# A graph network's last transition rewritten as one software pipeline, with earlier loads, a wider router and a finer weight split

## The diff under test

- The last transition has no stages any more. In step s, TensorE makes the last product of chunk s, the transposes of chunk s-5 and the router's product of chunk s-6, and VectorE and ScalarE go through steps in the same way. The layer-norm scale is formed for two chunks at a time. All of it is written out, where it was loops.
- ScalarE writes the transposed rows straight to their place in FT, which is now laid out by chunks; the copy by VectorE is gone.
- The router's weights are held as 128 columns, of which 8 are the weights and 120 are zeros. VectorE keeps the first 8 columns of the product.
- At step 15 of the last dense tile of each graph layer, SP issues the transition's weights and the z of the first two chunks, into buffers of their own. In the first transition the rest is as it was, but for a load of kept counts that now waits for the relu of these two chunks.
- GpSimd splits each shared weight in four parts, a cast and a subtraction in turn, and may prepare the first chunk of the shared expert once the last products are all done.

```diff
+SPLITS = 4
+ROUTER = 128
...
+        feats = FT[:, :].rearrange("p (c k n) -> p c k n", c=CHUNKS, k=KD)
+
+        def feat_chunk(c):
+            return feats[:, ds(c, 1), :, :].rearrange("p o k n -> p (o k) n")
...
-        W2B = cut(GNN, W_AT + 2 * KD * D, [KD, D])
+        W2B = cut(GNN, LO_AT, [KD, D])
...
+        Z_FIRST = nc.alloc_sbuf_tensor_at("first_z_tiles", [128, 2 * ZPIECE[1], KD, NODE], F32, offset=STAGE_AT)
...
-        WR = sb("WR", [128, KD, EXPERTS])
+        WR = sb("WR", [128, KD, ROUTER])
...
+        def pair_tiles(g):
+
+            return slice(4 * g, min(4 * g + 4, TILES))
+
+        def pair_ended(c):
+
+            return c // 2 if 0 <= c < CHUNKS and (c % 2 or c == CHUNKS - 1) else None
...
+                def load_ahead(layer=layer):
+
+                    sp.wait_ge(z_out[0], 16 * (TILES_OF[0] * layer + 2 * ZPIECE[1]))
+                    if layer == 0:
+                        sp.wait_ge(built, PAIRS * DENSE)
+                        sp.wait_ge(laid_dve, dve_laid(0, DENSE - 1))
+                        sp.wait_ge(staged_moved[0], 16 * (DENSE // 2))
+                    sp.wait_ge(laid_act, act_laid(layer, DENSE - 1))
+                    for tile, w in ((W1B, w1b), (W2A, w2a)) if layer == 0 else ((W2B, w2b),):
+                        sp.dma_start(tile, w.rearrange("(k p) o -> p k o", p=128)).then_inc(gnnw_in, 16)
+                    sp.dma_start(Z_FIRST[:, :, :, :].rearrange("p t k n -> p (t k n)"),
+                                 zs[layer][:, 0:2 * ZPIECE[1] * KD * NODE]).then_inc(z_in[0], 16)
...
                     i, h = divmod(g, TILES)
+                    if i == DENSE - 1 and h == 15:
+                        load_ahead()
...
-                for tile, w in ((W1B, w1b), (W2A, w2a)) if layer == 0 else ((W2B, w2b),):
-                    sp.dma_start(tile, w.rearrange("(k p) o -> p k o", p=128)).then_inc(gnnw_in, 16)
-                for g in range(len(ZPIECE) - 1):
+                if layer == 1:
+                    for a, b in PARTS:
+                        sp.dma_start(X[a:b, 0:2 * ZPIECE[1], :], by_tile(x)[a:b, 0:2 * ZPIECE[1], :]).then_inc(x_back[0], 16)
+                for g in range(1, len(ZPIECE) - 1):
...
+                    sp.wait_ge(relu_ready, KD * ZPIECE[1])
...
+                columns = KD * F // SPLITS
+                for n in range(2 * SPLITS):
+                    product, at = n // SPLITS, slice(n % SPLITS * columns, (n % SPLITS + 1) * columns)
+                    nc.gpsimd.tensor_copy(weight[:, 0, product, at], loaded[:, product, at]).then_inc(high, 1)
+                    pool.wait_ge(high, n + 1)
+                    nc.gpsimd.tensor_tensor(weight[:, 1, product, at], loaded[:, product, at],
+                                            weight[:, 0, product, at].bitcast(F32), ALU.subtract).then_inc(low, 1)
...
-                pool.wait_ge(feat2, CHUNKS)
-                pool.wait_ge(logit_kept, CHUNKS)
+                pool.wait_ge(y_ready, 2 * CHUNKS)
+                pool.wait_ge(half2, c + 1)
...
-                for g in range(len(ZPIECE) - 1):
-                    act.wait_ge(z_in[g], 16 * (layer + 1))
-                    if layer == 0:
+                if layer == 0:
+                    for g in range(len(ZPIECE) - 1):
+                        act.wait_ge(z_in[g], 16)
                         for c in range(ZPIECE[g], ZPIECE[g + 1]):
                             relu_norm(c, c % 2)
                             if c >= 2:
                                 keep_h1(c - 2, c % 2)
-                    else:
-                        chunks(act, relu_norm, ZPIECE[g], ZPIECE[g + 1])
-                if layer == 0:
                     for c in (CHUNKS - 2, CHUNKS - 1):
                         keep_h1(c, c % 2)
 
-
-            act.wait_ge(moments_mid, 1)
-            nc.scalar.activation(LN[:, 0, :], MV[:, :, 1], ACT.Sqrt, bias=EPST[0:NODE]).then_inc(ln2_std, 1)
-            act.wait_ge(ln2_ready, 1)
-
-            def turn_rows(c, p):
-                if not last(c):
-                    normalise(c + 1, 1 - p, staged)
+            def row_std(g):
+                act.wait_ge(moments_mid, g + 1)
+                t = pair_tiles(g)
+                nc.scalar.activation(LN[:, 0, t], MV[:, t, 1], ACT.Sqrt, bias=EPST[0:NODE]).then_inc(ln2_std, 1)
+
+            def keep_turned2(c):
                 act.wait_ge(turned, CHUNKS + c + 1)
-                wait_count(act, feat2, c - 1)
-                nc.scalar.copy(RT[p], turn_psum[p]).then_inc(half2, 1)
-
-            normalise(0, 0, staged)
-            chunks(act, turn_rows)
+                nc.scalar.copy(feat_chunk(c), turn_psum[c % 2]).then_inc(half2, 1)
+
+            for s in range(-1, CHUNKS + 7):
+                if 0 <= s - 6 < CHUNKS:
+                    keep_turned2(s - 6)
+                if pair_ended(s - 2) is not None:
+                    row_std(pair_ended(s - 2))
+                if s + 1 < CHUNKS:
+                    if s + 1 in ZPIECE:
+                        act.wait_ge(z_in[ZPIECE.index(s + 1)], 32)
+                    relu_norm(s + 1, (s + 1) % 2)
+                if 0 <= s - 4 < CHUNKS:
+                    act.wait_ge(ln2_ready, (s - 4) // 2 + 1)
+                    normalise(s - 4, s % 2, staged)
...
-                    pe.wait_ge(gnnw_in, 16 * 4)
-                    chunks(pe, last_product)
-
-
+
+            pe.wait_ge(gnnw_in, 16 * 4)
             pe.wait_ge(ffn_small_in, 32)
 
             def router(c, p):
-                if not last(c):
-                    turn2(c + 1, 1 - p)
                 pe.wait_ge(half2, c + 1)
                 wait_count(pe, logit_kept, c - 1)
                 for i in range(2):
                     for k in range(KD):
-                        t = nc.tensor.matmul(logit_psum[p][:, i, :], RT[p][:, k, i * NODE:(i + 1) * NODE],
+                        t = nc.tensor.matmul(logit_psum[p][:, i, :], feats[:, c, k, i * NODE:(i + 1) * NODE],
                                              WR[:, k, :], start=k == 0, stop=k == KD - 1)
                 t.then_inc(logit_done, 1)
 
-            def turn2(c, p):
-                turn(c, p, half2, CHUNKS)
-
-            turn2(0, 0)
-            chunks(pe, router)
+            for s in range(CHUNKS + 6):
+                if s < CHUNKS:
+                    last_product(s, s % 2)
+                if 0 <= s - 5 < CHUNKS:
+                    turn(s - 5, (s - 5) % 2, half2, CHUNKS)
+                if 0 <= s - 6 < CHUNKS:
+                    router(s - 6, s % 2)
...
-                else:
-                    for g in range(len(ZPIECE) - 1):
-                        dve.wait_ge(x_back[g], 32)
-                        chunks(dve, take_y, ZPIECE[g], ZPIECE[g + 1])
-                    row_stats(CHUNKS - 1)
-
-
-            dve.wait_ge(x2_stats, TILES)
-            row_moments(moments_mid)
-            layer_norm_scale(ln2_std, ln2_ready)
-            dve.wait_ge(ln2_ready, 1)
-
-            def route_in(c, p):
+
+
+            def keep_logits(c):
                 dve.wait_ge(logit_done, c + 1)
-                v.tensor_copy(feat[:, :, ds(CH * c, CH)], RT[p]).then_inc(feat2, 1)
-                v.tensor_copy(LOGIT[:, ds(2 * c, 2), :], logit_psum[p]).then_inc(logit_kept, 1)
-
-            chunks(dve, route_in)
+                v.tensor_copy(LOGIT[:, 2 * c:2 * c + 2, :], logit_psum[c % 2][:, :, 0:EXPERTS]).then_inc(logit_kept, 1)
+
+            for s in range(CHUNKS + 7):
+                if s < CHUNKS:
+                    if s in ZPIECE:
+                        dve.wait_ge(x_back[ZPIECE.index(s)], 32)
+                    take_y(s, s % 2)
+                elif s == CHUNKS:
+                    row_stats(s - 1)
+                if pair_ended(s - 1) is not None:
+                    dve.wait_ge(x2_stats, 2 * s)
+                    row_moments(moments_mid, pair_tiles(pair_ended(s - 1)))
+                if pair_ended(s - 2) is not None:
+                    layer_norm_scale(ln2_std, ln2_ready, pair_ended(s - 2) + 1, pair_tiles(pair_ended(s - 2)))
+                if 0 <= s - 7 < CHUNKS:
+                    keep_logits(s - 7)
+            dve.wait_ge(ln2_ready, PAIRED)
```

More of the change, by code:

```diff
@@ L60 @@
 ZPIECE = (0, 2, 6, 12, 18, CHUNKS)
+PAIRED = -(-CHUNKS // 2)
 F, NF, EXPERTS, TOPK = 1024, 1024 // 128, 8, 2
+SPLITS = 4
+ROUTER = 128
 ROW = D + 1 + EXPERTS
@@ L162, in build, with feat_part @@
         FT_AT = nc.sbuf_base - 4 * KD * N
-        feat = FT[:, :].rearrange("p (k n) -> p k n", k=KD)
+        feats = FT[:, :].rearrange("p (c k n) -> p c k n", c=CHUNKS, k=KD)
+        def feat_chunk(c):
+            return feats[:, ds(c, 1), :, :].rearrange("p o k n -> p (o k) n")
+        def feat_part(c, k):
+            return feats[:, ds(c, 1), k, :].rearrange("p o n -> p (o n)")
         WORDS, FEAT_WORDS = 4 * KD * F, 2 * KD * BLOCK
@@ L202, in build @@
         IDXC, DREL = gnn(SLOT_TILES * SLOTS).bitcast(I32), gnn(SLOT_TILES * SLOTS)
+        LO_AT = -(-used[0] // 8) * 8
```

(63 more changed lines are left out.)

## The computation

```python
h = _batchnorm(x, g0, b0)
h = relu(_gin_conv(h, src, dst, n, W1a, b1a, g1, bt1, W1b, b1b))
h = _gin_conv(h, src, dst, n, W2a, b2a, g2, bt2, W2b, b2b)
x = x + relu(h)
# _gin_conv: h = h + segment_sum(h[src], dst)
#            relu(_batchnorm(h @ W1 + b1) ...) @ W2 + b2, then relu
y = _layernorm(x)
shared = gelu(y @ W1s + b1s) @ W2s + b2s
rw = softmax(y @ Wr)                    # Wr is 256 x 8
topw, topi = top_k(rw, 2)
x = x + shared + routed(y, topw, topi)  # eight experts, 256 -> 1024 -> 256
```

## Baseline

| what | before |
|---|---|
| median of three runs | 2429.86 us (2429.8 to 2432.04) |
| profiled execution: its own time, its span | 2431.66 us, 2429.9 us |
| PE busy | 2226.6 us (92%) |
| DVE busy | 1263.7 us (52%) |
| ACT busy | 1229.5 us (51%) |
| POOL busy | 1145.7 us (47%) |
| mean granted TensorE clock | 0.962 |

### Its profile

The page is one execution under the profiler, slowest core; times in us unless marked ns, Lnnn a source line. Parts: engine busy times, 40 slices in busy tenths (PEclk is TensorE's granted clock), DMA queues, the critical chain, the costliest instruction groups (busy, mean ns, idle before and its releaser), DMA issues. The chain is left out here.

```text
span 2429.9 us, 40706 instructions
## 1 busy us (share of the span) xinstructions
PE 2226.6 (92%) x13600; PEld 1909.5 (79%) x13601; DVE 1263.7 (52%) x2956; ACT 1229.5 (51%) x2160; POOL 1145.7 (47%) x1008
## 2 busy tenths in 40 slices
PE   1789999999989999999997787888999999999997
PEld 1566666666668777777775787887999999999997
DVE  7676676676634333333336464555445454555443
ACT  2676666666634444444433544444544454444443
POOL 2627777777720477777750237761013232323222
PEclk9999999999989999999998578999999999999998
DMA  6368888888875788888869003330033332333222
GB/s 135 106 204 280 265 252 269 261 256 264 261 256 167 241 274 276 271 278 274 271 213 248 2 30 104 91 90 21 21 87 79 78 76 47 78 78 79 45 44 35
DMA packets 188520, 389.22 MB, mean 160 GB/s; under 512 B 30893, under 2 KB 114655, under 8 KB 187528
## 3 DMA queue, kind: packets, MB, share of 16 engines
q0 software_dynamic: 86560, 219.08, 33.1%
q1 hardware_dynamic: 75478, 137.24, 18.2%
q10 hardware_dynamic: 26386, 31.68, 4.1%
HBM read 276.40 MB, written 111.41 MB: 160 GB/s over the span
## 5 line engine op out<-in xcount | busy, mean ns | idle before, releaser
L679 POOL DMA_INDIRECT gathered_parts<-table,gnn x720 | 734.6, 1020 | 419.7 <-issue 182.6
L1136 PE MATMUL PS<-parts,counts 125*125 125x512 f32 x3000 | 906.6, 406 | 4.3 <-DVE parts L1503 2.4
L1136 PEld LDWEIGHTS PS<-parts,counts 125*125 125x125 f32 x3000 | 542.7, 187 | 115.5 <-DVE parts L1503 2.6
L1577 DVE TENSOR_SCALAR slot_hot<-gnn 128x125 fp32r<-128x125 f32 x720 | 218.9, 306 | 384.3 <-PE PS L1152 383.1
L755 POOL DMA_INDIRECT out<-H,TOKEN x104 | 186.1, 1790 | 451.6 <-DVE TOKEN L1833 418.7
L847 ACT CAST staged_counts<-PS 128x500 uint8<-128x500 f32 (+1 forms) x390 | 241.0, 625 | 169.7 <-PE PS L1072 167.2
L996 ACT ACTIVATE FT<-PS,B 128x256 f32<-128x256 f32 x416 | 174.5, 474 | 301.2 <-PE PS L1311 293.0
L1325 PE MATMUL PS<-weight,slot_gelu_parts 128*128 128x256 f32 x2496 | 311.8, 284 | 8.2 <-DVE slot_gelu_parts L1815 8.2
L1325 PEld LDWEIGHTS PS<-weight,slot_gelu_parts 128*128 128x128 f32 x2496 | 302.1, 190 | 10.1 <-DVE slot_gelu_parts L1815 10.1
L1311 PE MATMUL PS<-slot_feat_parts,weight 128*128 128x256 f32 x2496 | 308.2, 283 | 0.5 <-issue 0.5
L1311 PEld LDWEIGHTS PS<-slot_feat_parts,weight 128*128 128x128 f32 x2496 | 303.0, 190 | 1.1 <-issue 1.1
(11 more groups left out here) (230 smaller groups left out, 2501.3 us busy)
## 6 DMA issues: line engine op xcount, KB each, us to landing
kept_counts<-staged_counts SPq DMA_DIRECT2D x30, 781.2 KB, 5.6
table<-parts SPq DMA_DIRECT2D x50, 448.0 KB
slots<-gnn ACTq DMA_DIRECT2D x54, 265.0 KB, 5.4
H<-slots SPq DMA_DIRECT2D x51, 265.0 KB, 2.8
z<-gnn SPq DMA_DIRECT2D x100, 125.0 KB, 3.9
restaged_counts<-kept_counts SPq DMA_DIRECT2D x15, 781.2 KB, 6.9
staged_counts<-kept_counts SPq DMA_DIRECT2D x15, 781.2 KB, 6.8
gathered_parts<-table,gnn POOLq DMA_INDIRECT x720, 4.5
```

The source lines that it names most:

```text
L679: nc.gpsimd.indirect_dma_start(out=GATHERED[:, q % RING, s % PER, :].bitcast(F32), out_offset=None, in_=tables[layer], in_offset=bass.Indi ...
L1136: t = nc.tensor.matmul(sum_psum[0][i % 2], A32[0:NODE, h, :], H2[0:NODE, h, :], start=h == 0, stop=False)
L1577: v.tensor_scalar(HOT[:, n % HOTS, 0:NODE], IOTAN, DREL[:, s:s + 1], None, ALU.is_equal)\
```

## Forecast, written ahead of the run

TensorE's time per chunk, about 4.3 us, was to bound the pipelined last transition. Savings of 27 us there, 1 for the early first chunk and 4 in the first transition, less 1 for filling, gave 2399 us, range 2387 to 2414.

## Timing with the edit

The edit saved 2.3% of the run time.

| | before | after |
|---|---|---|
| median | 2429.83 us (2422.46 to 2432.04, 4 runs) | 2373.82 us (2368.6 to 2377.25, 4 runs) |
| profiled execution: its own time, its span | 2431.66, 2429.9 us | 2371.31, 2369.2 us |
| mean granted TensorE clock | 0.962 | 0.981 |

The ratio of after to before is 0.9767, with a 95% interval of 0.9743 to 0.9791: 56 us less, by the medians.

The account below looks back on a forecast made before the run.

Parts of the forecast that it names:

- TensorE's time per chunk would set the pace: Last transition: once pipelined, TensorE's own time per chunk, about 4.3 us, limits the speed.
- this time would be 4.3 us, as 1.59 + 0.89 + 1.80: Last transition, TensorE per chunk: weight loads of 1.59 us for the last product, 0.89 for transposes, 1.80 for the router.
- a danger to the pipeline: Last transition: with the whole pipeline at clock 0.50, each chunk costs 1.3 us more, 32 in all, ending near 2436.
- 88: Last transition: TensorE work left after the pace starts, 17 x 1.6 + 22 x 0.9 + 23 x 1.8 us.
- the prediction had 1394: Last transition: router ends at 1394 instead of 1421, including 4 us for drain and splits; 27 us saved.
- the zero columns would hide under the weight loads: Router products in the last transition: the 120 zero columns should hide under TensorE's weight loads.
- the pace could start once the x of chunk 6 is there, near 1302: Last transition: VectorE waits for this x until 1304.65, put at 1302 with first z and weights out of the queue.
- GpSimd's splits and the drain would cost 4 us together: End of the last transition: drain and VectorE delayed by splits add 4 us, from near 1390 to 1394.
- VectorE's step, put at 3 us under 4.3: Last transition: two additions, two statistics and small pieces take about 3 us, staying under TensorE's time per chunk.
- GpSimd's early first chunk would be the only gain behind the router, 1 us: Shared expert: preparing its first chunk ahead, not only at 1421.59, gives perhaps 1 us more.
- the first transition would start 4 us earlier: First transition: of ScalarE's 5.23 us wait for z, last batch-norm steps keep about 1, so 4 us saved.

## Review

### Why the prediction was wrong

It forecast the right direction and the right limit, and about half of the gain: 31 us, where 56 were measured. The main cause of the 56 us is that the router's work now runs at TensorE's full clock and next to the last products. Before, the separate router stage, from its first product to its last, took 58.6 us at a granted clock of 0.50. With nothing changed but the router's width (128 columns, 120 of them zeros) that stage took 35.6 us at 0.97, 23 us less, and the whole kernel 2401.71 in place of 2429.83 us, 28 us less. In the pipeline the last products keep the clock up nearly throughout: with 8 columns it was 1.00 for the fifty us up to 1350, and the changed kernel still took 2375.43 us. These are two ways to the same gain, not two gains.

With the parts added one after the other to the kernel before, the medians split the 56 us as follows: 28 us for the router at full clock, 7 us for the weights in quarters (2394.65), 16 us for the pipeline itself with GpSimd's earlier start (2379.02), 5 us for the early loads (2373.82). The 7 and the 5 us are small against the spread of the runs; for the 7 a stretch of the traces speaks, below, for the 5 only the waits. Another order would split them otherwise; in the pipeline the quarters are worth 11 us, since whole weights gave 2384.60.

- *That TensorE's time per chunk would set the pace*: right. It was busy for all of an undisturbed 29 us.
- *That this time would be 4.3 us, as 1.59 + 0.89 + 1.80*: this is the step that failed. The measured step was 3.07 us, with weight loads of 1.59, 0.57 and 0.95 us. The last two prices had been read in a stretch that the profile shows at a granted clock of 0.50, half of TensorE's 2.4 GHz, and carried to one that ran at 1.00. The first measured the same in both kernels, 1.59 us. The prediction named the 0.50, but weighed the clock only as a danger to the pipeline, not as something that the old stage paid for. With the prices at full clock the same sum is 17 x 1.6 + 22 x 0.57 + 23 x 0.95 = 62 us in place of 88: 26 us too much. The router's work ended at 1371.7; the prediction had 1394, or 1390 with the 4 us that it gave the first transition, so 18 us too late. The other terms took back the rest: the pipeline filled more slowly, and drain and splits took more than 4 us.
- *That the zero columns would hide under the weight loads*: right for the time they take, since the kernel with 8 columns was no faster (2375.43 us), and blind to what they do. In the stages of before they lift the clock from 0.50 to 0.97; in the pipeline they help mostly in the last steps, where the last products have ended: the clock was 0.62 without them (1360 to 1376) and 0.86 with them (1359.7 to 1371.7). Counting them as free had left out that they could pay.
- *That the pace could start once the x of chunk 6 is there, near 1302*: the mechanism was right, and the x came at 1298.8; the whole transition began 2.4 us earlier in that execution. What it had wrong is how full the pipeline is by then: TensorE had done seven last products, the transposes of two chunks and no router product, where the prediction had eight, three and two.
- *That GpSimd's splits and the drain would cost 4 us together*: too little. Six steps during the splits took 22.96 us in place of 6 x 3.07 = 18.4, so 4.5 us went to the splits alone. Without the quarters TensorE would have stood still for 11.23 us in one piece. VectorE's step, put at 3 us under 4.3, was some 2.5 us of work (23.64 of 29 us) under 3.07, so it had only half a us to spare, where 1.3 had been counted on.
- *That GpSimd's early first chunk would be the only gain behind the router, 1 us*: wrong by 11, as 12.3 us were gained there. The helper that was changed also splits the first routed expert's weights. Before, that held up one addition of VectorE for 13.73 us, and TensorE behind it for 9.68. The way from the last scatter to the first routed expert is 140.1 to 140.3 us in each of the four kernels with quarters, and 149.4 to 149.6 in each of the three without, so 9.4 of the 12.3 us are the quarters. The other 3 lie before the last scatter, and the kernel before with nothing but the wide router had them too, so they are not the first chunk's alone; their cause is open. The early first chunk itself cannot be told apart from this. The prediction read the helper's call that stood inside the changed stretch and not its second call.
- *That the first transition would start 4 us earlier*: 3.1 us, from 715.82 to 712.74, a number that also holds what the runs differ by until then. The wait itself fell from 5.23 to 0.82 us.

On VectorE's waits beside GpSimd's splits, the Trainium skill, "SBUF — State Buffer", section "Who interferes with whom", says that a VectorE instruction with two inputs in SBUF contends with a GpSimd instruction that reads SBUF, and that the loser is blocked for the whole of the other's instruction. The traces agree in part: with the weights split whole, an addition of 125x4 took 4.45 us beside a GpSimd subtraction of 4.82 us, and 0.16 us otherwise, while the addition that reads one input from PSUM stayed at 0.68 us beside the splits. By this rule the longest wait is the length of one GpSimd instruction, which is what the quarters cut. Two things go beyond it. An instruction of 125x4 with one input was held for 4.47 us beside the next subtraction. And the 13.73 us of before is longer than any single one of the four GpSimd instructions beside it (two casts of 3.75 us together, two subtractions of 8.96), so here one addition seems to have lost to all four in a row.

### What to carry to other kernels

Read the granted clock of the stretch from which a duration is taken, and price the instruction at the clock of the stretch to which it goes: a stage in which TensorE is busy for 60.77 of 64 us can still be at half its speed. Where such a stage shows 0.50, it is worth one trial with wider products or with other matmuls between, before anything is restructured; here wider products alone gave half of the gain. And before a change to a helper is priced, all its calls are to be looked up: here long GpSimd instructions over SBUF held up VectorE at both calls: with the weights split whole, 11.23 us of idle TensorE at the one call and 9.68 at the other.

### What the hardware showed unexpectedly

- TensorE's clock stayed at 0.50 through a stage of 61 us in which it was hardly ever idle, doing transposes of 125 columns and products of 8. The same stage with products of 128 columns had 0.97, and only its first chunk was at the low clock. In the changed kernel with products of 8 columns it was 1.00 from 1300 to 1350, where products of 256 columns stood between, dipped to 0.66 for 5 us after two waits of 1.8 us, and was 0.62 over the last 16 us, when the wide products had ended.
- The router's fp32 weight loads took 1.80 us per eight at the low clock and 0.95 at the high one (medians of a single load: 332 and 188 ns), and those of the transposes 0.89 and 0.57 per four: in these streams the loads follow the clock too, and not only the matmuls.
- Two programs that differ before the router only in how its small weights are set up went through the start of the last transition with 261 and 294 GB/s, and ended the residual stage some 6 us apart. Executions of one kernel spread over 7 to 16 us, which is why stretches between two events of a trace told the parts apart better than the totals.
